# Attention probabilities turned on TensorE in two steps, and two x buffers that swap roles

### Which function is being tuned?

```python
x = x + attention(layernorm(x), ctx, ctx)      # 16 heads of 32, causal, softmax over 256 keys
g, u = layernorm(x) @ w_gate.T, layernorm(x) @ w_up.T      # 512 -> 2048
x = x + (silu(g) * u) @ w_down.T                            # 2048 -> 512
```

### What does the change do?

Two edits. In FIRST and SECOND (the first 48 heads) the probabilities no longer go through `p_parts` and a DMA transpose. One tick after the exponential TensorE turns the three 128 x 128 float32 blocks of `probs` into PSUM (`pt_ps`); ScalarE takes the high half from there straight into `pt`, and VectorE the low half, also a tick later than before. `values` waits for that low half. From MIDDLE on heads go as before.

The second edit is to x: two buffers of four tiles each, `x_pairs`, take turns. Step i attends in one while the feed-forward of pair i - 1 works in the other, so the copy by `hand_over` and its semaphore are gone. SP no longer waits for its stores to land at the end of a step (but in LAST); instead `load_x`, now at tick 3, waits for the stores of the step before, whose buffer it fills. The diff, cut:

```diff
-LAG_V = 3
+LAG_T, LAG_V = 1, 3
...
-        x_ffn = sb("x_ffn", [P, T_PAIR, dim])
-        x_att = sb("x_att", [P, T_PAIR, dim])
+        x_pairs = sb("x_pairs", [P, 2, T_PAIR, dim])
...
+        first_dma = 2 * H_PAIR - HEADS
+        def on_pe(step):
+            return step in (FIRST, SECOND)
         def turns(n):
-            return 16 * (n // PT + 1)
+            return 16 * ((n - first_dma) // PT + 1)
...
-        def fed_x(step):
-            return x_att if step is LAST else x_ffn
+        def attended(i):
+            return x_pairs[:, i % 2]
+        def fed_x(i):
+            return x_pairs[:, (i - 1) % 2]
...
-            def hand_over(i, tiles):
-                sp.wait_ge(y_normed, tokens(i - 1, tiles[-1]) + 1)
-                sp.dma_start(x_ffn[:, tiles[0]:tiles[-1] + 1], x_att[:, tiles[0]:tiles[-1] + 1]).then_inc(x_ffn_loaded, 16)
             def load_x(i, step):
-                if not none(i):
-                    sp.wait_ge(x_ffn_loaded, 16 * i)
+                if i > 1:
+                    sp.wait_ge(out_stored, 16 * (tokens(i - 2, T_PAIR - 1) + 1))
                     sp.sem_inc(sp_passed, 1)
...
-                sp.dma_start(x_att[:, tiles], source).then_inc(x_att_loaded, 16)
+                sp.dma_start(attended(i)[:, tiles], source).then_inc(x_att_loaded, 16)
...
             def attention(i, t, step):
-                if t - 1 in step.heads:
+                if t - 1 in step.heads and not on_pe(step):
                     turn_probs(i, t - 1)
...
-                sp.wait_ge(out_stored, 16 * (tokens(i - 1, step.fed[-1]) + 1))
-                sp.sem_inc(sp_passed, 1)
+                if step is LAST:
+                    sp.wait_ge(out_stored, 16 * (tokens(i - 1, step.fed[-1]) + 1))
+                    sp.sem_inc(sp_passed, 1)
...
-                if step is not LAST:
-                    hand_over(i, before.y_tiles)
                 for t in range(TICKS):
-                    if t == 2 and step is not LAST:
+                    if t == 3 and step is not LAST:
                         load_x(i, step)
...
+            def turn_probs(i, t):
+                n = heads(i, t)
+                pe.wait_ge(exp_done, 2 * n + 2)
+                if n:
+                    pe.wait_ge(p_lo_done, n)
+                for k in range(3):
+                    mm = pe.transpose(pt_ps[:, k * P:(k + 1) * P], probs[:, t % 2, k * P:(k + 1) * P], ident[:])
+                mm.then_inc(pt_done, 1)
             def values(i, t):
...
-                pe.wait_ge(pt_loaded[heads(i, t) % PT], turns(heads(i, t)))
+                n = heads(i, t)
+                if n < first_dma:
+                    pe.wait_ge(p_lo_done, n + 1)
+                else:
+                    pe.wait_ge(pt_loaded[n % PT], turns(n))
...
+                        if part == 1 and on_pe(step) and t - LAG_T in step.heads:
+                            turn_probs(i, t - LAG_T)
                         if part == 1 and t - LAG_V in step.heads:
                             values(i, t - LAG_V)
...
             def mask_scores(i, t):
-                    dve.wait_ge(p_lo_done, heads(i, t) - 1)
+                n = heads(i, t) - 2
+                if n >= first_dma:
+                    dve.wait_ge(p_lo_done, n + 1)
+                elif n >= 0:
+                    dve.wait_ge(pt_done, n + 1)
...
             def split_probs_lo(i, t):
                 dve.wait_ge(p_hi_done, heads(i, t) + 1)
+                n = heads(i, t)
+                if n < first_dma:
+                    dve.scalar_tensor_tensor(out=pt[:, n % PT, 3:6].rearrange("p a n -> p (a n)"), in0=pt_ps[:, 0:3 * P],
+                                             scalar=P_SCALE, in1=pt[:, n % PT, 0:3].rearrange("p a n -> p (a n)"),
+                                             op0=ALU.mult, op1=ALU.subtract).then_inc(p_lo_done, 1)
+                    return
...
             def add_down(i, k, tile, step):
-                if k == 0 and tile == step.fed[0] and step is not LAST:
-                    dve.wait_ge(x_ffn_loaded, 16 * i)
...
-                        if part == 2 and t in step.heads:
-                            split_probs_lo(i, t)
+                        if part == 2 and t - (LAG_T if on_pe(step) else 0) in step.heads:
+                            split_probs_lo(i, t - (LAG_T if on_pe(step) else 0))
...
             def split_probs_hi(i, t):
                 n = heads(i, t)
+                if n < first_dma:
+                    act.wait_ge(pt_done, n + 1)
+                    if n >= PT:
+                        act.wait_ge(pv_done, n - PT + 1)
+                    act.activation(pt[:, n % PT, 0:3].rearrange("p a n -> p (a n)"), pt_ps[:, 0:3 * P], ACT.Copy,
+                                   scale=P_SCALE).then_inc(p_hi_done, 1)
+                    return
...
+                        if part == 1 and on_pe(step) and t - LAG_T in step.heads:
+                            split_probs_hi(i, t - LAG_T)
                         if part == 1 and t in step.heads:
                             exponentials(i, t)
-                            split_probs_hi(i, t)
+                            if not on_pe(step):
+                                split_probs_hi(i, t)
```

### What did one profiled run look like?

One profiled execution on the slowest core, in us unless ns is written; L12 is line 12 of the kernel. 1 busy time (PEld: TensorE's weight loads), 2 busy tenths in 40 slices (PEclk: granted clock), 3 DMA queues, 4 the chain that ended last, 5 costly groups with the idle time before them and its releaser, 6 DMA issues.

```text
span 1434.9 us, 23005 instructions
## 1 busy us (share of the span) xinstructions
PE 1325.8 (92%) x7488; PEld 1077.9 (75%) x7488; DVE 957.2 (67%) x2604; ACT 592.2 (41%) x1229; POOL 328.5 (23%) x275
## 2 busy tenths in 40 slices
PE   5557768999999999999999999999989999999998
PEld 4456657777777777777777877777777877778898
DVE  5658885678757776677747786577757786563433
ACT  5534443444345442454345443444344542431111
POOL 1045542121212221122222211222121211211111
PEclk9999998999999999999999999999999999999999
DMA  8999996988679785987678685897668794862253
GB/s 284 251 276 270 274 265 194 236 174 202 150 200 213 167 195 152 240 180 184 174 184 208 163 205 151 223 199 184 159 199 213 159 214 140 213 149 103 88 206 132
DMA packets 311557, 278.91 MB, mean 194 GB/s; under 512 B 221840, under 2 KB 252560, under 8 KB 310544
## 3 DMA queue, kind: packets, MB, share of 16 engines
q1 hardware_dynamic: 283024, 241.25, 66.1%
q10 hardware_dynamic: 28416, 36.20, 9.8%
HBM read 150.99 MB, written 20.97 MB: 120 GB/s over the span
## 4 chain that ended last, share of the span: by engine, by line
PE 79%; DVE 6%; DMA 4%; issue 3%; SPq 3%; ACT 2%; ACTq 2%; POOL 1%; DVEq 0%
PE gate_ps L723 22%; PE down_ps L702 22%; PE up_ps L723 22%; PE pv_ps L657 4%; PE score_ps L642 3%; ACTq L400 2%; PE turn_ps L615 2%; DMA stacks<-split 2%; DMA pt<-p_parts 2%; SPq L400 1%; SPq L501 1%; ACT probs L975 1%; DVE x_ffn L894 1%; PE score_ps L636 1%; DMA x_in<-x_dram 1%
## 5 line engine op out<-in xcount | busy, mean ns | idle before, releaser
L1122 POOL TENSOR_TENSOR h_lo<-h_full,h_hi 128x512 fp32r<-128x512 f32 (+1 forms) x144 | 172.2, 1196 | 702.5 <-ACT h_hi L1043 702.4
L975 ACT ACTIVATE probs<-probs,neg_max 128x128 f32<-128x128 f32 (+1 forms) x512 | 210.6, 450 | 228.5 <-DVE neg_max L820 198.7
L723 PE MATMUL gate_ps<-yt_hi,gu_hi 128*128 128x512 f32 (+1 forms) x576 | 221.9, 385 | 17.8 <-DVE h_full L873 16.7
L1043 ACT ACTIVATE h_hi<-h_full 128x512 fp32r<-128x512 f32 (+1 forms) x144 | 84.2, 584 | 363.5 <-DVE h_full L881 359.1
L723 PE MATMUL gate_ps<-yt_hi,gu_lo 128*128 128x512 f32 (+1 forms) x576 | 222.4, 386 | 0.0
L839 DVE SCALAR_TENSOR_TENSOR p_parts<-probs,p_parts 128x384 f16<-128x384 f32 x256 | 165.0, 645 | 83.9 <-ACT p_parts L1014 81.6
L723 PE MATMUL up_ps<-yt_hi,gu_lo 128*128 128x512 f32 (+1 forms) x576 | 220.1, 382 | 0.0
L723 PE MATMUL gate_ps<-yt_lo,gu_hi 128*128 128x512 f32 (+1 forms) x576 | 217.7, 378 | 0.0
L723 PE MATMUL up_ps<-yt_hi,gu_hi 128*128 128x512 f32 (+1 forms) x576 | 214.6, 373 | 0.0
L723 PE MATMUL up_ps<-yt_lo,gu_hi 128*128 128x512 f32 (+1 forms) x576 | 214.1, 372 | 0.0
L820 DVE CUSTOM_DVE_ANT_0 probs<-score_ps,mask 128x128 f32<-128x128 f32 (+1 forms) x512 | 161.9, 353 | 67.6 <-PE score_ps L642 60.1
(11 more groups left out here) (90 smaller groups left out, 1860.5 us busy)
## 6 DMA issues: line engine op xcount, KB each, us to landing
gu_lo<-gu_lo_dram SPq DMA_DIRECT2D x128, 512.0 KB, 4.5
dn_lo<-dn_lo_dram SPq DMA_DIRECT2D x64, 512.0 KB, 3.9
stacks<-split SPq DMA_DIRECT2D x360, 64.0 KB, 3.0
stacks<-split ACTq DMA_DIRECT2D x360, 64.0 KB, 3.6
x_in<-x_dram SPq DMA_DIRECT2D x16, 512.0 KB, 4.4
ctx_in<-ctx_dram SPq DMA_DIRECT2D x16, 512.0 KB, 5.7
gu_lo_dram<-gu_lo SPq DMA_DIRECT2D x16, 512.0 KB, 4.7
out_dram<-x_ffn SPq DMA_DIRECT2D x30, 256.0 KB, 4.4
```

What stands on the lines that cost most here:

```text
L723: mm = pe.matmul((gate_ps, up_ps)[u][:, columns(step)], gu_lo[:, gu_lo_buffer(i, a), u, k] if term == 2 else gu_hi[:, a, u, k], (yt_lo if ...
L975: act.activation(p, p, ACT.Exp, bias=neg_max[:, t % 2, tile:tile + 1], scale=-1.0).then_inc(exp_done, 1)
L1043: act.activation(h_hi[:, j % per, columns(step)], h_full[:, j % 2, columns(step)], ACT.Copy).then_inc(h_hi_done, 1)
L1122: pool.tensor_tensor(h_lo[:, j % per, columns(step)], h_full[:, j % 2, columns(step)], h_hi[:, j % per, columns(step)].bitcast(F32), ALU.s ...
```

### How long did it take before?

| | |
|---|---|
| time, median of 3 runs | 1440.74 us (1440.67 to 1442.99) |
| the profiled execution | 1436.85 us, of which the span of instructions is 1434.9 us |
| busy share of the span | PE 92%, PEld 75%, DVE 67%, ACT 41%, POOL 23% |
| FIRST, SECOND | about 0 to 82.9 us and 82.9 to 241 us |
| six MIDDLE steps | about 163 us each, up to 1217 us |
| LAST_HEADS, LAST | about 1217 to 1362 us and 1362 to 1435 us |

### Did it help?

Faster: a run takes 3.2% less time than it did.

The changed kernel takes 1394.35 us (median of 4 runs, 1394.04 to 1401.93) against 1441.87 us (4 runs, 1440.67 to 1444.93) for the kernel before on the same chip: a ratio of 0.968, 95% interval 0.9643 to 0.9717. The forecast was 1410 us in a range from 1384 to 1428. The profiled execution of the changed kernel took 1394.48 us, its span is 1392.4 us, 42.5 us less than before.

A forecast was written before the change was run, and what follows sets the result against it. TensorE bounds MIDDLE steps; DMA engines run at 0.91 and 1.00 in FIRST and SECOND, and later waits lie at step starts. Terms -2.6 - 8.5 - 19.5 = -30.6 us gave 1410 us, range 1384 to 1428.

The forecast's parts named there:

- FIRST, -2.6 forecast: FIRST, 16 heads: added transposes partly covered by mask gaps, +6.9, less removed waits, -9.5; sum -2.6 us, bounds +3.8 and -9.5.
- 4 + 9.5 = 13.5: FIRST: 4 us of transposes covered in mask gaps; 9.5 us of waits for turned block and collection removed.
- SECOND, -8.5 forecast: SECOND, 32 heads: 12 + 4 - 14.9 - 4.9 - 4.7 = -8.5 us, range -30 to +8.
- 12 - 4.7 = +7.3: SECOND: 32 heads' transposes add 12 us (8.6 to 21.8); a third of the clock loss returns, -4.7 (0 to -14).
- The +4 for ScalarE's exponentials: SECOND: TensorE's transposes wait behind ScalarE's exponential where it issues stack DMAs; +4 us, bounds 0 and 42.
- the removed 14.9 us: SECOND: TensorE's 9.2 and 5.7 us waits ahead of the product with the values, read as transposed-block waits, go.
- 38 us of relief (17 to 59): SECOND's DMA engines: transposes take 38 us of full engines (17 to 59), so share falls to 0.8 of the new length.
- Rival 1: FIRST and SECOND: DMA engines stay full, transposes were cheap, gain lost waiting for stacks; 1421 us, chance 0.17.
- Step starts, -19.5 forecast: Seven later starts, without copy and SP's stop: 14.5 us of waits and 5 us of clock won; -24 to -6.
- Rival 2: Step starts: stores and load of x, not the copy, slow ScalarE's issue; a third of gain stays; 1423 us, chance 0.12.
- Rival 3: First two steps: TensorE becomes the only bound and the clock stays high; -63.5 us, 1377 us, chance 0.14.
- Rival 4: First 48 heads: TensorE-ScalarE turn becomes serial, 1.32 us a head; 1469 us, chance 0.05; decides against from 0.72 us a head.

The follow-up runs named there:

- the GpSimd-waits run: Changed kernel, but GpSimd's first low weight part waits until both `y_in` of FIRST are made; 1395.35 us, ratio 0.9681 to the kernel before.
- The unused transposes: Changed kernel, plus SP issuing one old-size DMA transpose that nobody reads for each of the first 48 heads; 1409.95 us, ratio 0.9774 to the kernel before.
- with copies: Changed kernel, plus a plain SBUF copy of as many bytes, read by nobody, per head of the first 48; 1400.47 us, ratio 0.971 to the kernel before.

### Why the prediction held, and where it did not

**The places were right, the sizes and part of the reasons were not.** FIRST was over-sized, SECOND and the step starts were under-sized; the forecast lies 15.7 us above the median. That the time lies inside the range does not bear out the reading of SECOND.

**FIRST, -2.6 forecast, -0.7 measured.** The transposes cost TensorE what the row of the 1.2 GHz matmuls said: +11.5 us busy against +10.9. Idle time fell by 12.2 where my terms come to 4 + 9.5 = 13.5. That this is near is in part luck: the wait for the mask fell by 9.0 us (9.4 to 0.4), where I took 4, and the new wait for the PSUM bank, for which I had no term, took 5.9. So the heads ended 2.7 us earlier (the last collection at 70.28 and not 73.02). Of that, 2.0 us were lost to VectorE's `y_in`: with SP free the raw weights come earlier, GpSimd starts its first low part at 74.45, and `y_in`, issued 0.08 us later, takes 2.55 us; held apart it takes 0.55 (the GpSimd-waits run). The Trainium skill, "SBUF — State Buffer", section "SBUF: two separate sides", says that some VectorE operations and GpSimd take turns on a shared port pair, the loser blocked for the whole instruction; the rows agree roughly, as `y_in` ends at 77.08, 0.29 us after `gu_lo` (0.55 us from the end of `gu_lo` on would end at 77.34, so not all of it was blocked). An earlier end of FIRST is worth nothing by itself, though: in three runs it came 2.5, 2.5 and 5.0 us earlier and the total stayed.

**SECOND, -8.5 forecast, -15.6 measured.** By terms: busy +4.0 where transposes and clock come to 12 - 4.7 = +7.3, with the granted clock at 0.92 instead of 0.88; idle -19.5 where -14.9 - 4.9 + 4 = -15.8 was forecast. The low half fell to 549 ns, as expected (0.6 us), and all of the mask's 9.7 us went, of which I took half; the gate bank's 4.3 us, which I gave nothing, fell to 0.3. The +4 for ScalarE's exponentials was 0.6; in its place came 12.0 us for the bank that VectorE still reads, which I did not see. Moving VectorE's instruction does not win these back, so they show where TensorE meets VectorE and not what could be had. The range's upper end of +8 does not follow from its bounds: 21.8 for the transposes, 4 for ScalarE and 14.9 removed make +10.9 with nothing else won, and ScalarE's bound of 42 makes +48.9.

The step that failed is the reading that the removed 14.9 us "name the transposed block" and are won because the path no longer passes through it. The unused transposes put no block on the path and still took most of the first steps' gain back, 14.8 of 20.5 us. What pays in SECOND is mostly that the transposes no longer load the DMA engines and SP, and the waits show up under whatever name comes last: mask and gate with transposes in SECOND alone, stacks and mask with unused ones. For the engines I forecast 38 us of relief (17 to 59); at 1.56 us each 32 transposes are 50, the whole change gave 58 (with the copy of x and some other traffic in it), and the share came to 0.72, not 0.8.

**Rival 1** said that the engines would stay full since transposes are cheap for them. Its premise is wrong, its mechanism is seen where the load is put back: with the unused transposes the engines stay near full, scores wait 5.8 us for stacks, and SECOND stays at its old length. The Trainium skill's rule from "Advanced Engine Details and Errata", section "X-Bar Transpose (TRN2)", that transpose DMAs are as fast as regular ones, does not fit these rows: 1.56 against 0.62 us of full engines for the same bytes, 50 against 20 for 32 heads. The measurement decides. What remains open is how the 9.5 us between transposes and copies divide: SP also takes 1.30 us to issue a transpose and 0.52 for a copy, and that was not tried apart. SP's waits for these DMAs do not explain it: in SECOND they are 13.3 + 4.7 us in the slower of the two kernels, and 17.1 + 13.8 in the faster. The stacks that ScalarE issues there land after a median of 3.8 us in the changed kernel, 4.9 with copies and 5.3 with transposes, which speaks for the engines having a share in it but does not settle it.

**Step starts, -19.5 forecast, -26.2 measured.** Of 17.0 us waits I took 85%; idle time fell by all of 17.0. Of some 7 us lost to the clock I took 5; busy time for the same instructions fell by 9.1, and the granted clock over the six steps rose from 0.99 to 1.00. The 7 was itself too low, as the clock fell at five of the seven starts and not four: from 256 to 258 it was at 0.50 too, after TensorE had been busy for 0.73 of the 2 us from 252. The mechanism was incomplete: I named the copy's traffic and SP's stop side by side and did not ask what each does without the other. Alone they cost 5.1 and 7.7 us, together 32. The rows show how far: without the copy, a late SP issues its first transpose in 1.22 us and catches up; without the stop, it starts in time. Then the second transpose is 2.6 or 2.1 us later than in the changed kernel, and TensorE idles some 4 us more in all six steps; with both it is 6.2 us later, TensorE idles 18.7 us more and its clock falls as well. That the slack of the heads swallows the small delays and not the large one is my reading of this, not a run of its own. Why issues take longer behind a copy was not tried. Rival 2, that stores and load would keep the starts slow, is refuted: with both in place three stacks take 1.91 us (1.91 to 2.47 at the seven starts).

**Rival 3** (1377) would have needed TensorE to be the bound of the first steps; it still idles 23.8 us in SECOND. **Rival 4** (serial, slower) did not come: ScalarE's exponentials hold TensorE 0.6 us in all of SECOND, far from 0.72 us a head. Its loop shows in another place, the PSUM bank: 5.9 + 12.0 us over 48 heads, 0.37 us a head.

**What was to be seen after:** no waits for turned blocks before MIDDLE, the low half, the step starts with 0.5 us of waits for the gate bank and stacks at 0.64 us each came as written; the lengths of FIRST and SECOND did not, and the wait for the PSUM bank was not on the list.

### What carries over to other kernels?

When a stage has its DMA engines full, price a removed DMA by the time that it frees on the DMA engines and on the queue that issues it, not by the waits that name it; to learn that price, put the DMA back unused beside the new path. Two small delays at one place (a late issuer, a bulk copy ahead of it) can cost several times their sum, so measure them singly and together. A wait that vanishes when an instruction is moved, with the time unchanged, was a meeting point and not a cause.

### What the hardware did that was not expected

- A DMA transpose of 128 x 768 float16 within SBUF took 1.56 us of full engines and 800 packets, a copy of the same bytes 0.62 and 144, and SP needed 1.30 against 0.52 us to issue it.
- A stop of SP and a 1 MB copy cost 7.7 and 5.1 us alone, 32 together; the same copy to DRAM without a stop cost 0.5, within the spread of the runs. Behind the copy within SBUF SP needed 2.5 to 3.2 us to issue the first transpose, and 1.46 to 1.74 in the changed kernel.
- `y_in` on VectorE took 2.55 us instead of 0.55 beside a GpSimd operation that began 0.08 us earlier. The low half with one input in PSUM took 549 ns while GpSimd was busy 73.7 of 141.7 us; with both in SBUF it took 943.
